# Layernorm, mixed projections and decay of an attention layer joined in one phase, four mixing factors of a chunk side by side

**Trace summary.** The page is one execution under the profiler, slowest core; times in us unless marked ns, Lnnn a source line. Parts: engine busy times, 40 slices in busy tenths (PEclk is TensorE's granted clock), DMA queues, the critical chain, the costliest instruction groups (busy, mean ns, idle before and its releaser), DMA issues. The chain is left out here.

```text
span 1430.7 us, 28033 instructions
## 1 busy us (share of the span) xinstructions
PE 1239.6 (87%) x9088; PEld 908.9 (64%) x9088; DVE 1015.6 (71%) x2106; ACT 846.7 (59%) x1638; POOL 595.8 (42%) x598
## 2 busy tenths in 40 slices
PE   3776379787999997799999999999999986899998
PEld 2633345575677775566666666667666664677776
DVE  4744658666799998666666666666666655699997
ACT  1434234354687774566656666665666664687775
POOL 1224444133244443455545454545555523144441
PEclk9989679988999998899999999999999998999999
DMA  4000000000333230000000000000000000233332
GB/s 160 1 0 1 0 2 2 1 1 2 114 110 110 110 110 23 6 2 6 5 4 4 0 7 0 7 0 7 0 6 2 2 3 1 78 111 110 110 110 67
DMA packets 18487, 49.88 MB, mean 35 GB/s; under 512 B 2514, under 2 KB 9042, under 8 KB 14418
## 3 DMA queue, kind: packets, MB, share of 16 engines
q1 hardware_dynamic: 18420, 49.01, 9.8%
HBM read 47.67 MB, written 1.33 MB: 34 GB/s over the span
## 5 line engine op out<-in xcount | busy, mean ns | idle before, releaser
L1292 ACT ACTIVATE layer_prob<-layer_score,layer_neg_max 128x1024 f32<-128x1024 f32 (+7 forms) x256 | 188.9, 741 | 208.0 <-DVE layer_neg_max L1372 149.6
L1099 POOL TENSOR_TENSOR layer_prob<-layer_prob,layer_inverse 128x1024 f32<-128x1024 f32 (+7 forms) x128 | 146.8, 1147 | 302.5 <-DVE layer_inverse L1381 302.5
L1268 DVE COPY layer_probT<-layer_turned 128x384 f32<-128x384 f32 (+1 forms) x192 | 93.0, 484 | 171.9 <-PE layer_turned L1191 171.9
L1191 PE MATMUL layer_turned<-ident,layer_prob 128*128 128x128 f32 x1152 | 177.2, 282 | 34.4 <-ACT layer_probT L1273 31.4
L1796 ACT ACTIVATE layer_h<-layer_up,raw 128x512 f32<-128x512 f32 x272 | 184.6, 682 | 36.4 <-PE layer_up L1682 26.4
L1826 DVE TENSOR_TENSOR layer_gated<-layer_h,layer_gate 128x512 f32<-128x512 f32 x210 | 174.4, 840 | 15.1 <-DMA layer_gate<-layer_gate_rows 10.8
L1191 PEld LDWEIGHTS layer_turned<-ident,layer_prob 128*128 128x128 f32 x1152 | 125.6, 140 | 78.0 <-ACT layer_probT L1273 38.3
L1836 DVE TENSOR_TENSOR layer_h_lo<-layer_gated,layer_h_hi 128x512 fp32r<-128x512 f32 x210 | 171.4, 817 | 0.0
L1170 PE MATMUL layer_score<-layer_k,layer_q 64*128 64x512 f32 (+3 forms) x768 | 161.7, 526 | 3.7 <-DVE layer_q L1426 2.8
L1774 ACT ACTIVATE layer_h_hi<-layer_gated 128x512 fp32r<-128x512 f32 x210 | 131.8, 629 | 53.8 <-DVE layer_gated L1826 52.3
L1209 PE MATMUL layer_out<-layer_probT,layer_v 128*64 128x128 f32 x2304 | 154.0, 278 | 9.6 <-ACT layer_probT L1273 5.2
(11 more groups left out here) (264 smaller groups left out, 2451.4 us busy)
## 6 DMA issues: line engine op xcount, KB each, us to landing
layer_gate<-layer_gate_rows SPq DMA_DIRECT2D x30, 1024.0 KB, 4.6
raw<-in_experts SPq DMA_DIRECT2D x34, 257.0 KB, 2.7
rope<-in_rope SPq DMA_DIRECT2D x1, 2048.0 KB, 8.7
layer_w_in<-in_attn_in SPq DMA_DIRECT2D x8, 128.0 KB, 2.0
out<-x SPq DMA_DIRECT2D x1, 1024.0 KB, 5.1
layer_w_in<-in_attn_in SPq DMA_DIRECT2D x8, 64.0 KB, 1.7
layer_w_out<-in_attn_out SPq DMA_DIRECT2D x8, 64.0 KB, 1.7
maa_w<-in_maa_w SPq DMA_DIRECT2D x1, 320.0 KB, 7.9
```

The source lines that it names most:

```text
L1099: pool.tensor_tensor(row, row, inverse[:, n, 1:2].to_broadcast([P, P * (STEPS[n][1] + 1)]), ALU.mult).then_inc(scaled[1], 1)
L1191: mm = pe.transpose(turned[:, z % 2, P * (kb - lo):P * (kb - lo) + P], prob[:, n % NPROB, head, P * kb:P * kb + P], s.ident[:, :])
L1292: act.activation(prob[:, n % NPROB, head, 0:P * (i + 1)], score[:, at:at + P * (i + 1)], ACT.Exp, bias=neg_max[:, n, head:head + 1], accum ...
```

**Old kernel.**

- time, median of 3 runs: 1435.45 us (1431.65 to 1436.41)
- profiled execution: 1432.45 us, span 1430.7 us
- TensorE busy: 1239.6 us (87%)
- VectorE busy: 1015.6 us (71%)
- ScalarE busy: 846.7 us (59%)
- GpSimd busy: 595.8 us (42%)

**Task.**

```python
dxprev = _bidir_shift(x) - x                     # 0.5 * (left + right neighbour) - x
xxx = tanh((x + dxprev * time_maa_x) @ time_maa_w1)
mm = einsum('btfm,fmd->fbtd', xxx.reshape(Bn, Tn, 5, 32), time_maa_w2)
xw, xk, xv, xr, xg = (x + dxprev * (time_maa[f] + mm[f]) for f in range(5))
r, k, v = xr @ W_r.T, xk @ W_k.T, xv @ W_v.T
g = silu(xg @ W_g.T)
w = -exp(time_decay + tanh(xw @ time_decay_w1) @ time_decay_w2)
cs = cumsum(w);  cs_b = cs - w
cf, cb = clip(cs - cs[T//2], -60, 60), clip(cs_b - cs_b[T//2], -60, 60)
A_f = (r * exp(cf)) @ (k * exp(-cf)).T           # per head
A_b = (r * exp(-cb)) @ (k * exp(cb)).T
y = where(lower, A_f, A_b) @ v                   # then a norm per head, times g, @ W_o.T
```

**Patch.** One phase replaces the three. The layernorm works by chunk, its reciprocal root is a power on GpSimd, and two of the four chunks are normed by ScalarE. The neighbours are added and shifted by chunk, three of the sums on GpSimd. The decay's factor (f = 0) comes first for all four chunks, and then the other four factors chunk by chunk; their four matmuls use 32 rows of the weights each, and write four banks. The scans, clips, exponentials and factor products run between the items. The Silu of the gate moves into the chunk phase, in place over 1024 columns at tiles 2 and 3; the projection is only copied here. Each half of the tokens is clipped from one side only.

```diff
...
-def layernorm_phase(nc, s, tag, before):
...
-def mix_phase(nc, s, a, tag):
+def mix_decay_phase(nc, s, a, tag):
...
+        ITEMS = [(k, 0) for k in range(NC)] + [(k, f) for k in range(NC) for f in (1, 3, 2, 4)]
+        LOWS = [(c, half) for half in range(2) for c in range(NC)]
...
+        FACTORS = ((a.kf, FWD, -1.0, a.k), (a.kb, BWD, 1.0, a.k), (a.qf, FWD, 1.0, a.r), (a.qb, BWD, -1.0, a.r))
...
+        low = sb("low", [P, 2, NC, 512])
+        part, mixed = sb("part", [P, 2, 512]), sb("mixed", [P, 3, 512])
...
+        mm_bank, proj_bank = ps("mm", [P, NC, 512]), ps("proj", [P, 2, 512])
+        low_bank = ps("low_bank", [P, 2, 512])
+        decay_bank = low_bank[:, 1, :]
...
         def flat(ap, k):
...
+        def sides(c):
+            b, at = c // 2, 512 * (c % 2)
+            return (s.xT[:, b, at + z:at + z + 512] for z in range(3))
+        def add_neighbours(eng, c):
+            left, _, right = sides(c)
+            eng.wait_ge(xT_done, 2 * (c // 2) + 2)
+            eng.tensor_tensor(xx[:, c, :], left, right, ALU.add).then_inc(neighbours, 1)
         @block.vector
         def _(dve):
...
+            def x_stats(c):
+                for t in tiles(c):
+                    dve.bn_stats(stats[:, t, :], s.x[:, t, :]).then_inc(stats_done, 1)
+                for t in tiles(c):
+                    dve.wait_ge(stats_done, t + 1)
+                    dve.bn_aggr(moments[:, t, :], stats[:, t, :]).then_inc(moments_done, 1)
+            def norm(c):
+                dve.wait_ge(rstd_done, c + 1)
+                for t in tiles(c):
+                    dve.tensor_scalar(s.normed[:, t, :], s.x[:, t, :], moments[:, t, 0:1], rstd[:, t:t + 1],
+                                      ALU.subtract, ALU.mult).then_inc(normed_done, 1)
+            def shift(c):
+                _, middle, _ = sides(c)
+                dve.wait_ge(neighbours, c + 1)
+                dve.scalar_tensor_tensor(out=flat(dx, c), in0=xx[:, c, :], scalar=0.5, in1=middle,
+                                         op0=ALU.mult, op1=ALU.subtract).then_inc(dx_done, 1)
+                dve.wait_ge(dx_done, c + 1)
+                dve.scalar_tensor_tensor(out=xx[:, c, :], in0=flat(dx, c), scalar=s.maa[:, F:F + 1], in1=middle,
+                                         op0=ALU.mult, op1=ALU.add).then_inc(xx_done, 1)
+            def shifted_by(n):
+                k, f = ITEMS[n]
                 dve.wait_ge(mm_done, n + 1)
                 if n >= 2:
                     dve.wait_ge(mixed_done, n - 1)
...
+                dve.scalar_tensor_tensor(out=part[:, n % 2, :], in0=mm_bank[:, n % NC, :], scalar=s.maa[:, f:f + 1],
+                                         in1=flat(dx, k), op0=ALU.add, op1=ALU.mult).then_inc(part_done, 1)
+            def scan(b):
+                dve.wait_ge(zeroed, 2)
+                dve.wait_ge(decay_copied, 2 * b + 2)
+                if b:
+                    dve.wait_ge(clipped, 4 * b)
+                dve.tensor_tensor_scan(run[:, FWD, :], zeros[:, :], of(a.rate, b), 0.0, ALU.add, ALU.subtract).then_inc(run_step, 1)
+                dve.wait_ge(run_step, 2 * b + 1)
+                dve.tensor_tensor(run[:, BWD, :], run[:, FWD, :], of(a.rate, b), ALU.add).then_inc(run_step, 1)
+            def clips(b):
+                dve.wait_ge(run_step, 2 * b + 2)
+                if b:
+                    dve.wait_ge(grown, len(FACTORS) * b)
...
+                    for at, bound, op in ((slice(0, MID), 60.0, ALU.min), (slice(MID, T), -60.0, ALU.max)):
+                        dve.tensor_scalar(clip[:, way, at], run[:, way, at], run[:, way, MID:MID + 1], bound,
+                                          ALU.subtract, op).then_inc(clipped, 1)
+            def times_operand(b, n):
+                out, _, _, operand = FACTORS[n]
+                dve.wait_ge(grown, len(FACTORS) * b + n + 1)
+                dve.wait_ge(proj_copied, 8 * b + (9 if n in (KF, KB) else 10))
+                dve.tensor_tensor(of(out, b), of(out, b), of(operand, b), ALU.mult)
+            x_stats(0)
+            x_stats(1)
+            x_stats(2)
+            norm(0)
+            norm(1)
+            x_stats(3)
+            add_neighbours(dve, 0)
+            shift(0)
+            shift(1)
+            shifted_by(0)
+            shift(2)
+            shifted_by(1)
+            shift(3)
+            shifted_by(2)
+            shifted_by(3)
+            for n in range(NC, 2 * NC):
+                shifted_by(n)
+            scan(0)
+            for n in range(2 * NC, 3 * NC):
+                shifted_by(n)
+            clips(0)
+            scan(1)
+            for n in range(3 * NC, 4 * NC):
+                shifted_by(n)
+            clips(1)
+            times_operand(0, QF)
+            times_operand(0, QB)
+            for n in range(4 * NC, N):
+                shifted_by(n)
+            for n in range(len(FACTORS)):
+                times_operand(1, n)
         @block.gpsimd
         def _(pool):
+            pool.memset(power[:, :], -0.5).then_inc(zeroed, 1)
+            pool.memset(zeros[:, :], 0.0).then_inc(zeroed, 1)
+            pool.wait_ge(zeroed, 1)
+            for c in range(NC):
+                at = slice(TPC * c, TPC * c + TPC)
+                pool.wait_ge(moments_done, TPC * (c + 1))
+                pool.tensor_scalar(var_eps[:, at], moments[:, at, 1], LN_EPS, None, ALU.add).then_inc(var_done, 1)
+                pool.wait_ge(var_done, c + 1 + max(c - 2, 0))
+                pool.tensor_tensor(rstd[:, at], var_eps[:, at], power[:, :], ALU.pow).then_inc(rstd_done, 1)
+                if c >= 2:
+                    pool.tensor_scalar(neg_mean[:, at], moments[:, at, 0], -1.0, None, ALU.mult).then_inc(var_done, 1)
+                    pool.wait_ge(var_done, 2 * c)
+                    pool.wait_ge(rstd_done, c + 1)
+                    pool.tensor_tensor(shift_by[:, at], neg_mean[:, at], rstd[:, at], ALU.mult).then_inc(shift_known, 1)
+            pool.wait_ge(neighbours, 1)
+            add_neighbours(pool, 1)
+            add_neighbours(pool, 2)
+            add_neighbours(pool, 3)
             for n in range(N):
                 pool.wait_ge(part_done, n + 1)
                 if n >= 3:
                     pool.wait_ge(proj_done, n - 2)
...
+                pool.tensor_tensor(mixed[:, n % 3, :], part[:, n % 2, :], token_chunk(s.xT, ITEMS[n][0]), ALU.add).then_inc(mixed_done, 1)
+                if n >= 4 * NC:
+                    which, k = (n - 4 * NC) // 2, n % 2
+                    out, _, _, operand = FACTORS[which]
+                    pool.wait_ge(grown, which + 1)
+                    pool.wait_ge(proj_copied, 9)
+                    pool.tensor_tensor(flat(out, k), flat(out, k), flat(operand, k), ALU.mult)
         @block.tensor
         def _(pe):
...
+            def turn_input(c):
+                for t in tiles(c):
+                    pe.wait_ge(normed_done, t + 1)
+                    mm = pe.transpose(mm_bank[:, c, P * (t % TPC):P * (t % TPC) + P], s.normed[:, t, :], s.ident[:, :])
+                mm.then_inc(x_turned, 1)
+            def go_low(n):
+                c, half = LOWS[n]
+                pe.wait_ge(xx_done, c + 1)
                 if n >= 2:
                     pe.wait_ge(low_copied, n - 1)
...
+                pe.matmul(low_bank[:, n % 2, :], s.maa_w1[:, half, :], xx[:, c, :], start=True, stop=True).then_inc(low_done, 1)
+            def from_low(n):
+                k, f = ITEMS[n]
+                rows = slice(RANK * (f % 4), RANK * (f % 4) + RANK)
+                pe.wait_ge(low_copied, LOWS.index((k, f // 4)) + 1)
+                if n >= NC:
+                    pe.wait_ge(part_done, n // NC * NC)
+                elif n >= 2:
+                    pe.wait_ge(xT_done, n + 1)
+                pe.matmul(mm_bank[:, n % NC, :], s.maa_w2[rows, f, :], low[rows, f // 4, k, :], start=True, stop=True)\
+                  .then_inc(mm_done, 1)
             def project(n):
...
+                f = ITEMS[n][1]
                 pe.wait_ge(mixed_done, n + 1)
...
+                if n >= 2:
                     pe.wait_ge(proj_copied, n - 1)
                 if f == 2:
                     for j in range(TPC):
...
                     mm = pe.matmul(proj_bank[:, n % 2, :], s.mix_w[:, f, :], mixed[:, n % 3, :], start=True, stop=True)
                 mm.then_inc(proj_done, 1)
...
+            def decay(k):
+                pe.wait_ge(proj_copied, k + 1)
+                pe.wait_ge(low_copied, len(LOWS))
+                if k:
+                    pe.wait_ge(decay_copied, k)
+                pe.matmul(decay_bank, s.decay_w2[:, :], decay_low[:, k, :], start=True, stop=True).then_inc(decay_done, 1)
+            def factors(k):
+                for z in range(NC):
+                    from_low(NC + NC * k + z)
+            turn_input(0)
+            turn_input(1)
+            go_low(0)
+            turn_input(2)
+            turn_input(3)
+            go_low(1)
+            from_low(0)
+            go_low(2)
```

(139 more changed lines are left out.)

64 lines of the change are left out of this document (1 added, 63 removed).

**Predicted.** GpSimd was taken to bind the new loop: fill 25, items 22, stalls 10 and tail 5 make 62 us against 94.3, saving 32; less 3 for Silu, net minus 29, giving 1406 us, range 1396 to 1417.

**After the run.** About level: a run takes 0.33% less time than it did.

| | before | after |
|---|---|---|
| median of 18 runs each | 1433.12 us | 1429.38 us (1424.99 to 1435.65) |
| ratio after to before, 95% interval | | 0.9967 (0.9952 to 0.9982) |
| profiled execution | 1432.45 us, span 1430.7 us | 1433.79 us, span 1432.0 us |

The change makes the kernel 0.33% faster: 4.7 us by the ratio (1433.12 times 0.0033; the medians differ by 3.7 us), where 29 us were forecast. The profiled execution of after lies 4.4 us above its median. The table splits the two profiled spans; the fourth item's sum is taken as the end of the fill, because the first four items (the decay's factor) come first in both kernels.

What follows compares the result with a forecast made beforehand.

Steps and rivals of the forecast that it cites:

- new phase of 62 us: Layernorm, projections and decay pipelined by chunk: fill, loop, stalls and tail together 62 us against 94.3, a saving of 32 us.
- Fill, forecast 25 us: Start of the new phase: statistics, turn, shift and first four products form a chain; item 3 through GpSimd after about 25 us.
- strongest way to the other side: New phase: VectorE and GpSimd serialise, TensorE's clock falls with the gaps; over 95 us, kernel 1442 us; slower given 0.03.
- Four factors side by side: Loop: a chunk's four products use 32 rows each and overlap, relieving TensorE, so GpSimd's 1.18 us per item binds.
- Items, forecast 22 us: Loop: sixteen items in groups of four, some 5.4 us per group with its handover, 22 us in all.
- Decay, forecast 10 us of stalls and 5 us of tail: Loop: VectorE's scans, clips and factor products hold up GpSimd about 10 us more; tail: four products, 5 us.
- The contention: Loop: two-input work on both VectorE and GpSimd slows down, as an addition that took 3.19 us showed.
- Silu, forecast 3 us: Chunk phase, ahead of score copies: a 1.28 us table load and two passes of about 1.06 us each, 3 us given back.

**Why the prediction was wrong.**

The forecast was 1406 us, 29 us faster: a new phase of 62 us instead of 94.3 us, and 3 us given back in the chunk phase. Measured were 0.33% or 4.7 us. The main cause is that the new phase takes 85.2 us, 23.2 us more than forecast, in two parts. The fill, from the layernorm's start to the end of the fourth item's sum on GpSimd, takes 37.8 us instead of 25 us, and TensorE's fallen clock is 8.1 us of that: with spare products in its waits, and nothing else changed, the clock is 1.00 and the fill takes 29.7 us. The loop and its tail take 47.4 us instead of 37 us; with the decay's scans, clips and factor products left out they take 31.7 us, so that what is left there, the 16 items with the decay's matmuls and exponentials, is 9.7 us over the 22 us put down for the items.

- **Fill, forecast 25 us: the step that failed most.** It stood in the sum as one figure, with no term for TensorE's clock, although the stretch of the kernel before with the layernorm, the shifts and the low rank already ran at 0.70. In the fill after, TensorE runs at a granted clock of 0.62 and 0.58, and a 512-column fp32 product takes 2.08 us instead of the 1.02 us of the loop before at 1.00. TensorE waits there three times for 2.9 us for VectorE's shifts; in the loop before it was busy for 37.8 of 39.0 us. With spare products in those waits the clock is 1.00, the products take 1.12 us, the fill takes 29.7 us, and the whole kernel takes 1420.35 us instead of 1429.38 us. The Trainium skill, page "TensorE: Matmul & The Clock Gate", section "HAM oscillation — how this bites in real kernels", describes a matmul kernel whose clock is throttled again in each wait for input, so that the next burst starts at the lower one. The trace agrees in this: the product ahead of a wait of 2.94 us took 1.12 us, that behind it 2.08 us, and with the waits filled both take 1.12 us. In that kernel the bursts are shorter than the waits, while here 4.1 us of products stand between waits of 2.9 us. The clock did not come back as soon as the waits ended: with the queues reordered so that shifts and products no longer alternate, six products stood back to back from 82.17 us on, and yet the last four took 7.19 us at a clock of 0.60. That order gave only 3.4 us alone, and 0.6 us on top of the spare products. So the alternation in program order, the obvious suspect at 7.0 us a step, is not the main cost. Some 4 us of the fill, 29 us against 25 us, were not traced to one cause.
- **The prediction named the right danger and priced it away.** Its strongest way to the other side was that TensorE's clock falls with the gaps and that VectorE and GpSimd serialise. Both happened, the one in the fill and the other in the tail; even so the phase stayed at 85.2 us, below the 95 us named for that case.
- **Four factors side by side: right.** Four products with 32 rows each took 1.14 us. Before, products followed each other at 0.86 us (97.37 and 98.23 us in the timeline below), from which four are estimated at 3.4 us. GpSimd did become the pace: with the scans, clips and factor products left out, the later groups of four items began 5.2 and 5.8 us after one another, against 5.4 us forecast.
- **Items, forecast 22 us: too small.** Four groups at 5.4 us left out what is not a group. In the same run these were 3.25 us from the fourth sum to the first group, 4.5 us more in the first group (9.9 us), and 2.1 us after the last one (7.5 us less 5.4 us). That is 9.9 us, and the loop is 9.7 us over the forecast. In the first group the four decay products share one bank with ScalarE's exponentials between them. Giving them two banks shortened that group by just 0.9 us, since VectorE's scan then held up the next product step; what the bank costs without the scan is open.
- **Decay, forecast 10 us of stalls and 5 us of tail: right in size.** Without the scans, clips and factor products the loop and tail are 15.7 us shorter. The forecast 10 and 5 us were not measured apart, and the clock of the loop rose from 0.81 to 1.00 with the same edit. Of the 26.8 us that the decay phase took by itself, 11.1 us were hidden or saved and the rest was not. GpSimd's columns add up to the 15.7 us: 7.1 us for its share of the factor products, 3.8 us more for its 16 sums (a mean of 1434 instead of 1182 ns), and 6.5 us more idle time in front of the sums, less 1.7 us that the phase ends sooner after GpSimd's last instruction. The contention is the one that the prediction foresaw: a sum beside a scan took 3.00 us (1.09 us alone), and products on VectorE and GpSimd took 2.28 and 2.24 us beside each other (1.21 and 1.28 us alone). The Trainium skill, page "SBUF — State Buffer", section "SBUF: two separate sides", calls the port pair of these two engines an exclusive lock that one instruction holds to its end, not a shared bandwidth; the trace agrees: in each of these pairs one instruction takes about as long as both in turn, and in the run that gave the decay products two banks, where the sum began first, the sum took 1.09 us and the scan 3.02 us instead of 2.29 us.
- **Silu, forecast 3 us: too large.** The last merge of scores in the chunk phase came 88.9 us after its start, against 88.1 us before, 0.8 us more with the gate's Silu in it. In the runs made from the kernel after, with the same Silu, the distance was 88.6 to 90.2 us, so that with one profile of each it is 0.5 to 2.1 us more. The table load of 1.28 us fell into a wait.
- **Given back elsewhere, not forecast.** The state phase took 20.6 us instead of 19.6 us, at a granted clock of 0.75 instead of 0.85. The rest of the chunk phase's 2.2 us lies from the last merge on: 20.7 us instead of 19.4 us with the same program. From the state phase on nothing but the Silu changed in the program, yet by the ratio about 5 of the 9.6 us that were gained by its start were gone at the end.

Two products that follow each other in the loop before:

```profile
97.37 1.02 PE L496 MATMUL layer_mix_mm<-layer_mix_low,maa_w 128*128 128x512 f32 x2
...
98.23 1.02 PE L486 MATMUL layer_mix_proj<-layer_mix_mixed,mix_w 128*128 128x512 f32 x2
```

The last merge of the chunk phase in the timeline, before and after (the phases begin at 179.78 and 171.25 us):

```profile
267.89 3.69 DVE L867 COPY_PREDICATED layer_chunk_score<-rest_holds,layer_chunk_rest 64x256 f32<-64x256 uint8 x8 [1.25 <-ACT layer_chunk_score L838]
```
```profile
260.19 3.67 DVE L973 COPY_PREDICATED layer_chunk_score<-rest_holds,layer_chunk_rest 64x256 f32<-64x256 uint8 x8 [1.42 <-PE layer_chunk_rest L858]
```

The last layer, whose program is the same, before and after:

```profile
1200.70:1430.70 230.00, 213.06 (x887) 160.58 (x887) 203.88 (x357) 165.00 (x275) 83.76 (x96) 0.96 0.26 91
```
```profile
1197.00:1432.00 235.00, 219.15 (x887) 166.20 (x887) 203.97 (x357) 165.70 (x275) 83.46 (x96) 0.93 0.26 89
```

TensorE's granted clock is 0.96 and 0.93 there, and the layer takes 230.0 and 235.0 us. It took 235.0 us in the run with the queues reordered, 234.8 and 234.9 us in the two with spare products, 229.7 us without the decay's work and 229.9 us with two banks for the decay's products. With one profile of each kernel it stays open whether the kernel decides which of the two values it is, or chance. Chance has a share in the whole time: of the 18 executions of the kernel after, the two fastest (1424.99 and 1425.20 us) had a mean granted clock of 0.947 and 0.946, and the three slowest (1433.79 to 1435.65 us) of 0.936 to 0.938. The profiled one is among the slowest, 4.4 us above the median, so its 5.0 us are not to be put down to the change as they stand.

**What to carry to other kernels.**

When a phase is cut into chunks to overlap engines, give TensorE's clock a term of its own, as its new duty may not get that of the full loop before: here products of 1.02 us became 2.08 us, and filling the waits with spare products gave back 9 us of the whole kernel. Work that is moved beside a pipeline is hidden only in part if the engines that pace the pipeline have to do it: of 26.8 us of decay, done on the same VectorE and GpSimd that pace the items, 15.7 us stayed visible. Count a pipeline's first group and its ends apart from its steady pace; they were 9.9 us here beside groups of 5.4 us.

**What was not expected of the hardware.**

- Thirteen spare products in TensorE's queue shortened the fill by 8.1 us although they stood in the same in-order queue: the products that matter fell from 2.08 to 1.12 us.
- A scan on VectorE slowed GpSimd's sum beside it from 1.09 us (alone, without the decay's work) to 3.00 us, while the scan itself kept its 2.29 us.
- The last layer, with the same instructions, took either about 230 us (229.7 to 230.0) or about 235 us (234.8 to 235.0) in seven profiles, at a granted clock of 0.96 and 0.97 in the first case and of 0.93 and 0.94 in the second.
